# Input loads split into pieces and issued by the first projections' program

**Profile.** One profiled execution on the slowest core, in us unless ns is written; L12 is line 12 of the kernel. 1 busy time (PEld: TensorE's weight loads), 2 busy tenths in 40 slices (PEclk: granted clock), 3 DMA queues, 4 the chain that ended last, 5 costly groups with the idle time before them and its releaser, 6 DMA issues. The chain is left out here.

```text
span 1804.4 us, 25875 instructions
## 1 busy us (share of the span) xinstructions
PE 1671.3 (93%) x9970; PEld 785.9 (44%) x9970; DVE 1272.1 (70%) x1818; ACT 1192.6 (66%) x2434; POOL 199.1 (11%) x187
## 2 busy tenths in 40 slices
PE   6999999999999999869999999999887788699997
PEld 3433333333333333245444444455565455344443
DVE  4888888888888888168788678675476566255555
ACT  4578888888788888845677777777536664333432
POOL 1100000000000000041001000111245000000100
PEclk9899999999999999989899999999978899699999
DMA  1000000000000000010000000000100000202220
GB/s 62 1 1 1 1 1 1 1 1 1 1 1 1 1 1 1 1 47 1 1 1 1 1 1 1 1 2 1 37 1 1 12 1 28 122 20 94 100 90 21
DMA packets 7274, 29.98 MB, mean 17 GB/s; under 512 B 680, under 2 KB 2736, under 8 KB 4848
## 3 DMA queue, kind: packets, MB, share of 16 engines
q1 hardware_dynamic: 7152, 28.33, 4.2%
HBM read 27.15 MB, written 1.18 MB: 16 GB/s over the span
## 5 line engine op out<-in xcount | busy, mean ns | idle before, releaser
L910 DVE TENSOR_REDUCE a_part_max<-a_ps 128x2 f32<-128x1024 f32 x512 | 602.9, 1221 | 90.6 <-PE a_ps L713 90.0
L895 ACT ACTIVATE a_probs<-a_ps 128x512 f32<-128x512 f32 x1024 | 532.9, 615 | 130.7 <-PE a_ps L808 128.5
L910 DVE TENSOR_REDUCE f_part_max<-f_ps 128x2 f32<-128x1024 f32 (+3 forms) x320 | 328.3, 1062 | 126.9 <-PE f_ps L713 66.4
L808 PE MATMUL a_ps<-a_q_shift,a_KA 64*128 64x512 f32 x1024 | 367.1, 446 | 4.0 <-POOL a_q_shift L692 2.7
L895 ACT ACTIVATE f_probs<-f_ps 128x512 f32<-128x512 f32 (+3 forms) x640 | 300.4, 538 | 102.2 <-PE f_ps L808 49.5
L808 PEld LDWEIGHTS a_ps<-a_q_shift,a_KA 64*128 64x128 f32 x1024 | 166.2, 186 | 290.4 <-ACT a_probs L895 275.2
L713 PE MATMUL a_ps<-a_KA,a_q_open 64*128 64x512 f32 x1024 | 276.1, 466 | 4.9 <-DVE a_part_max L910 4.2
L828 PE MATMUL a_psO<-a_probs,a_VA 128*32 128x512 f32 x2048 | 274.6, 608 | 3.9 <-ACT a_probs L895 3.9
L808 PE MATMUL f_ps<-f_q_shift,f_KA 64*128 64x512 f32 (+3 forms) x640 | 223.8, 436 | 5.5 <-POOL f_q_shift L692 2.5
L713 PE MATMUL f_ps<-f_KA,f_q_open 64*128 64x512 f32 (+3 forms) x640 | 169.0, 428 | 7.3 <-DVE f_part_max L910 6.1
L808 PEld LDWEIGHTS f_ps<-f_q_shift,f_KA 64*128 64x128 f32 x640 | 106.1, 188 | 150.2 <-ACT f_probs L895 138.7
(11 more groups left out here) (343 smaller groups left out, 1776.7 us busy)
## 6 DMA issues: line engine op xcount, KB each, us to landing
t_c_all<-c_rows SPq DMA_DIRECT2D x16, 1024.0 KB, 7.6
experts_w<-in_experts SPq DMA_DIRECT2D x1, 3264.0 KB, 12.0
W<-in_weights SPq DMA_DIRECT2D x1, 1574.0 KB, 6.4
out<-X SPq DMA_DIRECT2D x4, 256.0 KB, 6.6
K<-in_consts SPq DMA_DIRECT2D x1, 644.0 KB, 7.0
R<-in_rows SPq DMA_DIRECT2D x1, 530.0 KB, 6.0
W<-in_weights SPq DMA_DIRECT2D x1, 512.0 KB, 6.8
mx_conv_rows<-in_conv_rows SPq DMA_DIRECT2D x1, 512.0 KB, 3.3
```

The source lines that it names most:

```text
L808: mm = pe.matmul(bank(r)[:, lo:512], g.KA[rows, 2 * n + jp, P * s:P * s + P], q_shift[rows, u % 2, jp, lo:512], start=True, stop=not diag)
L895: nc.scalar.activation(probs[:, st % 2, j, lo:512], bank(r)[:, lo:512], ACT.Exp, scale=SCALE).then_inc(ring_read, 1)
L910: dve.tensor_reduce(part_max[:, 4 * q + 2 * jp:4 * q + 2 * jp + 2, c], ps1[:, k % 2, :, 0:b - a], AX_X, ALU.max).then_inc(max_read, 1)
```

**Old kernel.**

- time, median of 3 runs: 1801.58 us (1801.46 to 1815.37)
- profiled execution, its own time: 1806.22 us
- its span in the trace: 1804.4 us
- granted TensorE clock, mean over the span: 0.964 of full
- PE busy: 1671.3 us (93%)
- DVE busy: 1272.1 us (70%)
- ACT busy: 1192.6 us (66%)
- start of the first TensorE instruction: 13.66 us

**Computes.**

```python
x = L0_attn_inputs                       # (1, 2048, 128), float32
q = split_heads(x @ Wq + bq)             # 16 heads of 8
k = split_heads(x @ Wk + bk)
v = split_heads(x @ Wv + bv)
weights = softmax(q @ k.T / sqrt(8))
x = layernorm(x + (weights @ v) @ Wo + bo)
...  # a rotary causal attention with a mixture of experts,
...  # a state-space mixer with an MLP, and a second mixture of experts
```

**Patch.**

`load_stage` is gone. A class `Loads` issues the same inputs in ten transfers, from SyncE's stream in the first call of `front_stage`: X in four quarters, K and W in two parts each. TensorE and the others wait in that program for the piece that they use. The two clears on GpSimd move into the same program, and ScalarE's fill of `q_spread` and its four casts of constants move to the end of its stream there.

```diff
-def load_stage(g, aps):
-    ...
-            sp.wait_ge(loaded, 80)
-    ...
+class Loads:
+    def __init__(self, g):
+        self.x = [g.sem("x_in%d" % b) for b in range(NB)]
+        self.ident, self.first, self.cols, self.rest = (g.sem("loaded_" + x) for x in ("ident", "first", "cols", "rest"))
+
+    def issue(self, sp, g):
+        aps = g.aps
+        tokens = aps["x"].rearrange("(t p) e -> p t e", p=P)
+        a, b = W_COLS["wq"][0], W_COLS["wk"][1]
+
+        def x_block(n):
+            sp.dma_start(g.X[:, 4 * n:4 * n + 4, :], tokens[:, 4 * n:4 * n + 4, :]).then_inc(self.x[n], 16)
+
+        x_block(0)
+        sp.dma_start(g.K[:, 0:P], aps["consts"][:, 0:P]).then_inc(self.ident, 16)
+        sp.dma_start(g.W[:, a:b], aps["weights"][:, a:b]).then_inc(self.first, 16)
+        x_block(1)
+        sp.dma_start(g.C[:], aps["cols"]).then_inc(self.cols, 16)
+        x_block(2)
+        x_block(3)
+        sp.dma_start(g.K[:, P:K_N], aps["consts"][:, P:K_N]).then_inc(self.rest, 16)
+        sp.dma_start(g.R[:], aps["rows"].partition_broadcast(P)).then_inc(self.rest, 16)
+        sp.dma_start(g.W[:, b:W_LATER], aps["weights"][:, b:W_LATER]).then_inc(self.rest, 16)
+        sp.wait_ge(self.rest, 48)
...
+                if loads:                                  # SyncE
+                    loads.issue(sp, g)
...
+                if loads:                                  # GpSimd
+                    pool.memset(g.half[:], -0.5).then_inc(half_in, 1)
+                    pool.memset(g.q_spread[:].bitcast(F32), 0.0).then_inc(sel_clear, 1)
                 pool.memset(g.k_spread[:].bitcast(F32), 0.0).then_inc(sel_clear, 1)
...
+                    if loads:                              # TensorE, turn_x
+                        pe.wait_ge(loads.x[b], 16)
+                        if b == 0:
+                            pe.wait_ge(loads.ident, 16)
...
+                    if loads:                              # TensorE, project
+                        pe.wait_ge(loads.first, 16)
...
+                    if loads:                              # ScalarE, high; VectorE's split has the same
+                        act.wait_ge(loads.cols, 16)
...
-                    act.wait_ge(sel_clear, 1)              # end of ScalarE's stream
+                    act.wait_ge(sel_clear, 2)
+                    fill_spread(g, g.q_spread, Q_PARTS, sel_in)
                     fill_spread(g, g.k_spread, K_PARTS, sel_in)
+                    nc.scalar.copy(g.ident_r[:], g.k("ident")).then_inc(sel_in, 1)
+                    act.wait_ge(loads.rest, 48)
+                    for name, dst in (("ident_h", g.ident_h), ("mask_qk_h", g.mask_qk), ("mask_kq_h", g.mask_kq)):
+                        nc.scalar.copy(dst[:].rearrange("p h i -> p (h i)"), g.k(name)).then_inc(sel_in, 1)
...
-        load_stage(g, aps)
+        loads = Loads(g)
```

More of the change, by code:

```diff
@@ L183, in fill_spread, with front_stage @@
         g.nc.scalar.copy(cols[:, :, a, :], heads).then_inc(done, 1)
-def front_stage(g, pre, wq, wk, bq, bk, first, rope, tail=None, eps=1e-5):
+def front_stage(g, pre, wq, wk, bq, bk, first, rope, tail=None, loads=None, eps=1e-5):
     nc = g.nc
@@ L209, in front_stage @@
         sel_clear, sel_in, v_ones = S_("k_spread_clear"), S_("k_spread_in"), S_("v_ones")
+        half_in = S_("half_in")
         xt_ps, xt_sb, xrt_ps, xrt_sb = S_("xt_ps"), S_("xt_sb"), S_("xrt_ps"), S_("xrt_sb")
@@ L428, in split @@
                     dve.wait_ge(high_in, i + 1)
+                    if loads:
+                        dve.wait_ge(loads.cols, 16)
                     dve.tensor_scalar(cut[:, i % 2, :], dst[:, 0, cols(b)].bitcast(I32), HIGH_BITS, None,
@@ L2486, in layers, with attention @@
         g.ident_r = g.sb(ctx, "ident_r", [P, P], F32R)
-        load_stage(g, aps)
-        def attention(pre, causal, wq, wk, wv, bq, bk, bv, tail=None):
+        loads = Loads(g)
+        def attention(pre, causal, wq, wk, wv, bq, bk, bv, tail=None, loads=None):
             with ExitStack() as actx:
@@ L2496, in attention @@
                     g.k_spread = g.sb(lctx, pre + "k_spread", [P, 2, NP * P], F32R)
-                    front_stage(g, pre, wq, wk, bq, bk, NB - 1 if causal else 0, causal, tail)
+                    front_stage(g, pre, wq, wk, bq, bk, NB - 1 if causal else 0, causal, tail, loads)
                 attention_stage(g, pre, causal, wq, wv, bq, bv)
@@ L2501, in layers @@
             g.OT = g.sb(octx, "OT", [P, NG, S], side="right")
-            attention("a_", False, "wq", "wk", "wv", "bq", "bk", "bv")
+            attention("a_", False, "wq", "wk", "wv", "bq", "bk", "bv", loads=loads)
             attention("f_", True, "fq", "fk", "fv", "fbq", "fbk", "fbv", ("wo", "bo"))
```

**Forecast.** The loading program was taken to bound the kernel's start, TensorE idle until 13.66 us. Minus 9.1 (earlier start), plus 1.7 (ScalarE), plus 0.2 (clock) made about minus 7.2 us: 1794.4 us, range 1790 to 1800 us.

**Effect.** Run time stayed within half a per cent, down by 0.46%.

The changed kernel takes 1796.62 us (median of 19 runs, 1795.05 to 1809.24) against 1805.84 us of the kernel before, run on the same chips (19 runs, 1798.93 to 1817.11). The ratio is 0.9954, 95% interval 0.9939 to 0.9969: faster by 0.46%, some 8 us (the two medians lie 9.2 us apart). The profiled execution took 1796.62 us, its span is 1794.8 us and its mean granted clock 0.967.

What follows compares the result with a forecast made beforehand.

Steps and rivals of the forecast that it cites:

- the earlier start: First transposes, needing only X's first quarter and the identity, start near 4.6 us in place of 13.66 us: 9.1 us earlier.
- later quarters come sooner than TensorE consumes them: Front: the same bytes had all landed by 11.35 us, while the front took 11.5 us; no wait counted for later quarters.
- What ScalarE's moved work gives back: Before the attention: a second fill and four casts end ScalarE near 26.6 us, some 1.7 us behind VectorE; the attention waits.
- the lower clock after the longer pause: Attention's start: TensorE's longer idle stretch may prolong the lower clock; 0.2 us in the sum, at most half a microsecond.
- The way to the other side: Long attention stages: granted clock falls otherwise; one hundredth is 17 us, about 1811 us; slower by over 1% given 0.03.

**Why the prediction held, and which of its steps did not.**

**The main cause, the earlier start, held.** The forecast was that the first transposes would start near 4.6 us in place of 13.66 us, as they need only a quarter of X and the identity, and not all five transfers. They started at 3.91 us, 9.75 us sooner, and 7.82 us of that were left at the attention's first matmul (17.37 in place of 25.19 us). Two runs show that this is the gain, and that it is not the loading program as such: with the program merged but all five transfers awaited, TensorE started at 11.72 us and the kernel took 1803.3 us, as before (ratio 1.0002, 0.999 to 1.0015); with five whole transfers in their order of use, each awaited by itself, it started at 9.28 us and took 1801.53 us (0.9992, 0.9983 to 1.0001); with X in quarters and K and W in two parts it takes 1796.62 us (0.9954, 0.9939 to 0.9969). The identity's 64 KB landed 2.6 us after their issue, and X needed 6.3 us as 1 MB, 2.4 times as long for sixteen times the bytes. The Trainium skill, page "DMA: Bandwidth & Descriptors", section "Anatomy of one DMA", splits a transfer's time into a fixed part of about 2 us and one that grows with the bytes; its fit is for the path that GpSimd issues, and these, which SyncE issues, agree in kind.

**The time itself.** Forecast were 1794.4 us, 1790 to 1800 us, as 7.2 us under 1801.58 us, the median of three executions of the kernel before. Against 1805.84 us, its median of 19, the same 7.2 us would have given 1798.6 us, so it is in part luck that 1796.62 us lies so near.

**A step that failed: that later quarters come sooner than TensorE consumes them.** TensorE waited 1.21 us for the second quarter, which was fourth in the queue: issued at 2.22 us, behind the identity and the weights, and landed at 6.20 us. VectorE's end of the projections moved by 9.16 us (24.87 to 15.71 us) and not by the start's 9.75 us, so the front lost 0.6 us. The four traces with X in quarters agree: 11.76 to 12.58 us from the first transposes to VectorE's end, against 10.40 to 11.41 us in the four with X whole.

**What ScalarE's moved work gives back: the mechanism held, the size was a little off.** Foretold were 1.7 us behind VectorE, measured 1.35 us (17.06 against 15.71 us). With `q_spread` and `ident_r` made in an earlier idle stretch of ScalarE, and the rest in the second layer, the attention's first matmul came 1.36 us sooner, at 16.01 us (0.75 us sooner in a second pair of traces), and in both traces some 0.3 us behind VectorE's end, so it was ScalarE that held it.

**A term mis-sized: the lower clock after the longer pause.** The forecast counted 0.2 us, and at most 0.5 us. Call the stretch from the attention's first matmul to its first score matmul behind the softmax maxima the start-up. Four traces (two of the kernel before, two with the constants made early) have a pause of TensorE of 2.4 us ahead of it, and it took 46.1, 46.2, 46.3 and 46.2 us; four (two of the changed kernel, and those with whole transfers) have a pause of 3.73 us, and it took 47.0, 49.0, 46.9 and 50.3 us. So the longer pause came with 0.6 to 4.2 us more. In the first four the granted clock fell to 0.50 only when TensorE was at work again, and rose 3.5 to 4.1 us behind the attention's start; in the other four it had fallen within the pause, and rose 5.1 to 12.8 us behind that start. In the changed kernel's first trace the start-up lost 0.9 us: the granted clock was 0.50 from the attention's start until past 22 us. How much of this is the pause's own doing is not shown: ahead of the second attention the pause was 2.3 to 2.6 us in all eight traces, and the start-up behind it took from 45.0 to 57.6 us. The Trainium skill, page "TensorE: Matmul & The Clock Gate", section "What's actually happening", says that "the default state is throttled, and activity releases the throttle"; the 0.50 behind each of these eight pauses agrees, and the release came after anything from 3.5 to 12.8 us of work.

**The sum.** Foretold: minus 9.1, plus 1.7, plus 0.2, so minus 7.2 us. In the two first traces: minus 9.75 at the start, plus 0.59 for the second quarter, plus 1.35 for ScalarE, less 0.01 in the hand-over to the attention's program (minus 7.82 us at its first matmul), plus 0.9 in the start-up: minus 6.9 us when the first scores begin. Too little was taken off for the earlier start, and too little put back for the quarter and the clock, and that these errors met is luck. Of the gain of some 8 us, 0.46% of 1805.84 us, the start explains some 7 us; the interval of the ratio, 5.6 to 11.0 us, holds it.

**What the start does not explain.** The two first traces lie 9.6 us apart, of which 3.1 us arose from the second layer on; 2.2 us in its projections, at 0.87 in place of 0.80 of the clock. That a better clock by itself made the gain was not borne out: with the same program and the first transposes put back to 11.72 us, the time was back at 1803.3 us. Executions at like mean clocks say the same. In one comparison of both kernels the kernel before took 1802.0 to 1804.0 us at 0.969 and the changed one 1794.62 and 1795.11 us at 0.970; at 0.964 to 0.966 the medians were 1805.89 and 1798.73 us. So some 7 us stay where the clock is alike. What the medians show beyond that goes also by how often an execution draws a low clock, 0.957 to 0.961 here: 9 of 23 of the kernel before, 2 of 12 of the changed one, too few to put down to the change. Whether a part of those 2.2 us belongs to the change is open too, since one stream of instructions there took from 40.2 to 42.4 us in four traces of three kernels.

**The way to the other side.** The forecast's way to a longer time was a clock that falls otherwise over the long attention stages, priced at 1811 us. Three of the changed kernel's 31 timed executions came near that: 1809.21, 1809.24 and 1811.18 us, at mean clocks of 0.957 to 0.959. In the one that was profiled, 1811.18 us, it was not the long stage, 700.0 us at 0.99 as against 699.3 us, but the second attention's start-up: 57.6 us at a clock of 0.73 in place of 46.0 us at 0.96. It is a draw of the execution and not shown to be the change's doing, for the kernel before has such executions too, of 1812.96 to 1817.19 us at 0.959 to 0.961.

**What to carry to other kernels.**

Where a first stage needs a slice of an input, let it wait for that slice alone: the merge without pieces, with ScalarE's constants moved to its end, was worth nothing, pieces in their order of use some 8 us. Look at what moves in exchange: work put at the end of another engine's stream holds the next program back if that engine then ends last, 1.35 us here, and the longer pause that it made on TensorE came with 0.6 to 4.2 us more behind it, at the lower clock. A saving of some 2 us in 1800 may be plain in the timeline and not to be seen in the time: with the constants made early, the second layer was reached 2.5 us sooner in the first traces, and the two kernels timed side by side took 1798.25 and 1798.69 us.

**What the runs showed of the hardware.**

TensorE may stay at its lower level, 1.2 GHz, long after it has become busy. In the changed kernel's second trace the granted clock was 0.50 in the second attention's start-up from 812 to 836 us though TensorE was busy all the time (windows of that trace):

```profile
812.00:816.00 4.00, 4.00 (x10) 2.15 (x10) 1.52 (x2) 2.03 (x4) 0.00 (x0) 0.50 0.01 4
...
832.00:836.00 4.00, 4.00 (x15) 1.99 (x14) 2.30 (x3) 1.37 (x2) 0.00 (x0) 0.50 0.00 0
836.00:840.00 4.00, 4.00 (x19) 3.09 (x17) 1.82 (x2) 0.79 (x2) 1.20 (x1) 0.59 0.00 0
```

In the first trace of the same kernel that start-up ran at 0.79 in its first 8 us and at 1.00 from 812 us on. What makes it rise so late in one execution and early in another, the traces don't show.

A longer pause of TensorE can cost the clock before the work begins again. Ahead of the first attention TensorE paused 2.35 us in the kernel before and 3.73 us in the changed one. The granted clock was still 1.00 through the whole of the shorter pause, and had fallen by the end of the longer one. The kernel before, then the changed one (pause, and the stretch in which the clock rose again):

```profile
22.90:25.20 2.30, 0.01 (x1) 0.04 (x1) 1.90 (x4) 1.44 (x5) 0.05 (x1) 1.00 0.00 0
...
29.00:30.00 1.00, 1.00 (x6) 0.60 (x4) 0.78 (x1) 0.53 (x1) 0.00 (x0) 0.94 0.00 0
```

```profile
13.70:17.30 3.60, 0.00 (x0) 0.00 (x0) 1.94 (x4) 3.36 (x13) 0.00 (x0) 0.80 0.00 0
...
22.00:23.00 1.00, 1.00 (x5) 0.45 (x3) 0.41 (x1) 0.69 (x2) 0.00 (x0) 0.66 0.00 0
```
